# Perceiver layer: last attention chunk scaled in PSUM, row maxima in another order and sent by SyncE

## The chip, the cores and the metric

The kernel runs on one core of one Trainium2 chip. The metric is the time of one execution on the device, in microseconds. Engines are named as in the profile: PE is TensorE (PEld its weight loads), DVE is VectorE, ACT is ScalarE, POOL is GpSimd, SP is SyncE, which issues most of the transfers.

## The reference, cut to what matters

One layer with three residual blocks on `x` of shape (2, 512, 512): cross attention to a context of 8192 keys, then causal attention with 16 heads of width 32 from low-rank projections, then a mixture of 16 experts with an attention of its own. The change lies in the second block:

```python
c_q, c_kv = x @ W_dq, x @ W_dkv                      # 512 -> 128
Q, K, V = c_q @ W_uq, c_kv @ W_uk, c_kv @ W_uv       # 16 heads of 32
scores = jnp.einsum('bqhd,bkhd->bhqk', Q, K) / math.sqrt(32)
attn = jax.nn.softmax(jnp.where(causal, scores, -jnp.inf), axis=-1)
out = jnp.einsum('bhqk,bkhd->bqhd', attn, V).reshape(2, 512, 512)
x = x + out @ W_o
```

All is float32. Products of full precision are made from a high and a low half of each operand, in three passes.

## The kernel before

`attention_and_experts` holds the second block and the expert projections. Every engine has its instructions in one written order, and semaphores between them; nothing is planned at run time.

**Heads.** PE's loop runs over k from 0 to 17. In iteration k it makes the six units of probabilities of head k (`unit`: transposed scores, with the negated row maxima as two extra rows of the contraction, and the causal mask added by a product), the eight score tiles of head k + 2 whose row maxima DVE takes (`row` on PE, `row_max` on DVE), and the products with V for one of the 16 pairs of heads and batch (`value`, s = k - 2; each s fills one of two PSUM banks `PV`: 64 rows of unscaled outputs and, in the other 64 rows, the sums of probabilities). Row tile t covers 128 to 512 columns, by t modulo 4; two banks take turns, so a tile waits for the reduction of the tile two before it.

**Row maxima.** When the eight tiles of head h are reduced, PE transposes the maxima (`turn_max`, L1138), ACT negates and rounds them (`max_high`, L1369), DVE makes the low half (`max_low`, L1525), and POOL sends both as single rows into `qk3` (`max_rows`, L972). The first unit of head h waits for both (`max_in`).

**SP's queue.** SP issues three loads per head (`load`, L927, 256 KB each) once the head four before it has made its units. After the loads of heads 10 and 14 stands `spread`: it stores inverse sums to memory (L940), waits until the store has landed (L941), and reads them back broadcast to 32 rows, four transfers (L945). A last `spread` follows the loop.

**Chunks.** The outputs of heads 4c to 4c + 3 form chunk c. For chunks 0 to 2, ACT copies outputs and sums out of PSUM, POOL scales the outputs by the inverse sums that `spread` brought back and splits them into halves (`normalise`, L1015 to L1017). For the last chunk (s = 12 to 15) ACT copies the outputs (L1387), DVE takes the reciprocal of the sums from PSUM (`invert_pair`, L1563), and POOL scales and splits (`normalise_pair`, L1026 to L1028).

**Output projection.** `output(t, chunks)` (L1247) makes tile t from the four chunks, waiting for each chunk's halves; the chunks 0 to 2 of the first four tiles come ahead of their chunk 3, likewise for tiles 4 and 5. Between the projection of tiles 6 and 7 and after it stand the transpositions (L1257) and router logits (L1264) of the third block, then the expert products (L1278), which last to 778 us.

Of the kernel before, what the change touches and what calls it, by code (L numbers as in the profile page):

```python
# [779 lines left out]
def attention_and_experts(nc, T, io):  # L780
# [24 lines left out]
               14: ((1, 2), (1, 3), (1, 4)), 15: ((1, 5), (1, 6), (1, 7))}  # L805
    TURN_AT = 13
    with ExitStack() as ctx:
        m = Mem(nc, ctx)
# [74 lines left out]
        sums_in, inv_ready, spread_in = [m.sem(f"sums_in{i}") for i in range(2)], m.sem("inv_ready"), m.sem("spread_in")  # L883
        late_inv, inv_out, inv_rows = m.sem("late_inv"), m.sem("inv_out"), nc.dram_tensor("inv_rows", (P, P), F32).ap()
        eps_set, scale3_ready = m.sem("eps_set"), m.sem("scale3_ready")
# [30 lines left out]
        with nc.Block() as block:  # L916

            @block.sync
            def _(sp):
# [26 lines left out]

                for h in range(NH):
                    load(h)
                    if h in (10, 14):
                        spread((h - 10) // 4)  # L950
                spread(2)
# [14 lines left out]
            def _(pool):  # L966
                link = chained(pool, pool_step)
                def max_rows(h):
                    j = h % HC
                    pool.wait_ge(max_lo, h + 1)  # L970
                    for i in range(2):
                        pool.dma_start(qk3[j][3 * DK + i:3 * DK + i + 1, 0].bitcast(F32),  # L972
                                       mrow[h % 2][i][:].bitcast(F32)).then_inc(max_in[j], 16)

                pool.wait_ge(T["weights_in"], T["weights_total"])
# [43 lines left out]

                def normalise_pair(s):  # L1020
                    pair, b = divmod(s, B)
                    c, at = pair // 2, slice(2 * (pair % 2) * DK, (2 * (pair % 2) + 2) * DK)
                    pool.wait_ge(o_split, 2 * (DC - 1) + s - LAST)
                    pool.wait_ge(o_copied, s + 1)
                    pool.wait_ge(late_inv, s - LAST + 1)
                    link(pool.tensor_tensor(oT[at, c, side(b)], oT[at, c, side(b)], hb[at, s % 2], ALU.mult))  # L1026
                    link(pool.tensor_copy(oThi[at, c, side(b)], oT[at, c, side(b)]))
                    pool.tensor_tensor(oTlo[at, c, side(b)], oT[at, c, side(b)], oThi[at, c, side(b)].bitcast(F32),  # L1028
                                       ALU.subtract).then_inc(o_split, 1)
# [12 lines left out]
                pool.wait_ge(o_split, 2 * (DC - 1) + NS - LAST)  # L1042

# [18 lines left out]
            def _(pe):  # L1062
# [60 lines left out]

                def row(h, t):
                    j, b, q = h % HC, t // QT, t % QT
                    n = h * NT + t
                    if t == 0:
# [3 lines left out]
                    pe.matmul(ps[:, ROW + t % 2, 0:(q + 1) * P], qk3[j][0:3 * DK, 0, t * P:(t + 1) * P],  # L1131
                              qk3[j][0:3 * DK, 1, b * S:b * S + (q + 1) * P], start=True, stop=True).then_inc(row_ready, 1)
# [22 lines left out]
                def value(pair, b, tiles):  # L1155

                    s = pair * B + b
                    if 0 in tiles:
                        if s == 0:
                            pe.wait_ge(val_copied, NT)  # L1160
                            pe.wait_ge(qk_lo, NG)
                        pe.wait_ge(p_ready, (2 * pair + 1) * NU + (b + 1) * 3)
                        if s >= 2:
                            pe.wait_ge(o_copied, s - 1)
# [29 lines left out]
                for n in range(NG):  # L1194
                    group(n)
                    if n % 2:
                        val(n // 2)
                    for h, t in ROWS_AT.get(n, ()):
                        row(h, t)
                    if n == TURN_AT:  # L1200
                        turn_max(0)
# [4 lines left out]
                for k in range(NH + 2):  # L1206
                    def rows(*ts):
                        if k + AHEAD < NH:
                            for t in ts:
                                row(k + AHEAD, t)  # L1210

# [20 lines left out]
                    rows(4)  # L1232
                    units(3)
                    rows(5)
# [5 lines left out]
                def output(t, chunks):  # L1240
# [3 lines left out]
                    for d in chunks:  # L1244
                        pe.wait_ge(o_split, B * d + t // QT + (3 if d == DC - 1 else 1))
# [52 lines left out]
                output(6, range(DC))  # L1298
                pe.wait_ge(o_copied, NS)
                pe.wait_ge(late_inv, NS - LAST)  # L1300
                turn(0)
# [38 lines left out]
            def _(act):  # L1340
# [38 lines left out]
                def outputs(s):  # L1379
# [3 lines left out]
                    if s == 0:  # L1383
                        act.wait_ge(wo_split, 1)
                    if pair // 2 == SPREAD_IN[0]:
                        act.wait_ge(o_split, B)
# [51 lines left out]
                for k in range(NH + 2):  # L1438
                    for u in range(NU if k < NH else 0):
                        probs(k, u)  # L1440
                        if u == 1 and k + 1 < NH:
                            max_high(k + 1)
                        if u == 2 and k >= 2:
                            outputs(k - 2)
                        if u == 3 and 2 <= k < LAST + 2:
                            sums(k - 2)
                    if k == NH:
                        act.activation(primed[:, 0:1], varp[:, NT - 1:NT], ACT.Sqrt).then_inc(colsq_copied, 1)
                    if k >= NH:
                        outputs(k - 2)  # L1450
                act.wait_ge(colsq_ready, 1)
# [20 lines left out]
            def _(dve):  # L1472
# [40 lines left out]

                def row_max(h, t):
                    n = (t % QT + 1) * P
                    if t == 0 and h >= 2:
                        dve.wait_ge(max_turned, h - 1)
                    dve.wait_ge(row_ready, h * NT + t + 1)
                    dve.tensor_tensor_reduce(out=ps[:, ROW + t % 2, 0:n], in0=ps[:, ROW + t % 2, 0:n], in1=tri[:, S - n:S],  # L1519
                                             scale=1.0, scalar=LOWEST, op0=ALU.add, op1=ALU.max,  # L1520
# [18 lines left out]
                for n in range(NG):  # L1539
                    group_lo(n)  # L1540
                    for h, t in ROWS_AT.get(n, ()):
                        row_max(h, t)
                    if n == TURN_AT:
                        max_low(0)
# [6 lines left out]
                for h in range(2, NH):  # L1551
                    row_max(h, 0)
                    row_max(h, 1)
                    max_low(h - 1)
                    for t in range(2, NT):
                        row_max(h, t)
                        if t == 2 and h in (8, 12):
                            invert((h - 8) // 4)
                def invert_pair(s):
                    pair = s // B  # L1560
                    v0, l0 = 2 * (pair % 2) * DK, (2 - 2 * (pair % 2)) * DK
                    dve.wait_ge(pv_ready, s + 1)
                    dve.reciprocal(hb[v0:v0 + 2 * DK, s % 2], ps[l0:l0 + 2 * DK, PV + s % 2]).then_inc(late_inv, 1)  # L1563

                max_low(NH - 1)
                invert(2)
                for s in range(LAST, NS):
                    invert_pair(s)

# [363 lines left out]
```

## Time and profile before

| | |
|---|---|
| three runs | 901.78 us median (899.08 to 902.01) |
| profiled execution | 901.04 us, of which the span from the first to the last instruction is 899.2 us |
| busy: PE / PEld | 854.2 us (95%) / 713.5 us (79%) |
| busy: DVE / POOL / ACT | 458.3 (51%) / 299.5 (33%) / 241.7 us (27%) |
| mean granted clock of TensorE | 0.984 |

The span is that of one core. PE's matmuls are pipelined, so its busy share is near its limit without being a peak rate; the idle time of the other engines costs nothing by itself. A clock of 1.00 is the full 2.4 GHz, 0.50 is 1.2 GHz.

### The profile page before, as it was taken

To read this page: it belongs to the slowest core of one execution; us is meant where nothing else is said; L and a number is where in the kernel's file an instruction comes from. 1 tells how busy PE (TensorE), PEld (TensorE's weight loads), DVE (VectorE), ACT (ScalarE), POOL (GpSimd) and SP (SyncE) were. 2 spreads that over 40 slices of the span, in tenths; PEclk is the share of its full clock that TensorE was granted. 3 is DMA by queue.
4 is the path that set the end of the run, shared out by engine and by line. 5 is a ranking of instruction groups with operands and counts; after the bars stand their busy time and mean duration, and the time that the engine had idled before them with its cause. 6 is when DMAs were issued, how large, how long until landed. Compare 5 with 4: busy or idle time off the path is not lost. (4 is left out here: it accounts for less than half of the span.)

```text
span 899.2 us, 13393 instructions
## 1 busy us (share of the span) xinstructions
PE 854.2 (95%) x4707; PEld 713.5 (79%) x4707; DVE 458.3 (51%) x995; ACT 241.7 (27%) x516; POOL 299.5 (33%) x258
## 2 busy tenths in 40 slices
PE   6888999999998998999998999999999999899997
PEld 5667888888886765565556899999999999777885
DVE  5945444444444848676562662233222333267777
ACT  4332323232322275565531700000000000133221
POOL 0009722333203021234377333533533533012333
PEclk9999999999999999999998989999999999999999
DMA  8233211111100115656332103122121110000001
GB/s 336 97 106 106 59 59 48 58 47 58 47 0 3 47 28 125 131 114 138 86 89 57 56 1 94 47 76 64 47 90 50 47 58 0 1 1 10 14 24 48
DMA packets 49179, 57.73 MB, mean 64 GB/s; under 512 B 4776, under 2 KB 33392, under 8 KB 48624
## 3 DMA queue, kind: packets, MB, share of 16 engines
q1 hardware_dynamic: 47344, 56.99, 21.7%
q8 instruction: 25, 0.41, 0.2%
q0 software_dynamic: 1792, 0.19, 0.2%
q14 instruction: 18, 0.15, 0.1%
HBM read 42.25 MB, written 2.15 MB: 49 GB/s over the span
## 5 line engine op out<-in xcount | busy, mean ns | idle before, releaser
L1644 DVE SCALAR_TENSOR_TENSOR acc<-ps,w,acc 128x384 f32<-128x384 f32 x120 | 74.2, 619 | 173.4 <-PE ps L1278 173.4
L1278 PE MATMUL ps<-expert_hi,head_qkT 128*128 128x384 f32 x512 | 132.4, 339 | 0.0
L1278 PE MATMUL ps<-Wv_hi,head_qkT 128*128 128x384 f32 x512 | 130.4, 336 | 0.0
L1278 PEld LDWEIGHTS ps<-expert_hi,head_qkT 128*128 128x128 f32 x512 | 93.8, 191 | 0.0
L1278 PEld LDWEIGHTS ps<-Wv_hi,head_qkT 128*128 128x128 f32 x512 | 92.6, 188 | 0.0
L1278 PE MATMUL ps<-expert_lo,head_qkT 128*128 128x384 f32 x256 | 86.5, 338 | 0.0
L1278 PE MATMUL ps<-Wv_lo,head_qkT 128*128 128x384 f32 x256 | 86.0, 336 | 0.0
L1861 DVE SCALAR_TENSOR_TENSOR x<-ps,w,x 128x512 f32<-128x512 f32 x96 | 68.3, 750 | 19.6 <-PE ps L1766 19.6
L1519 DVE CUSTOM_DVE_ANT_0 ps<-ps,tri 128x128 f32<-128x128 f32 (+3 forms) x128 | 62.6, 504 | 29.5 <-PE ps L1131 29.4
L1776 ACT COPY qkT<-ps 128x512 f32<-128x512 f32 x4 | 2.2, 596 | 253.7 <-PE ps L1717 253.7
L539 ACT ACTIVATE probs<-probs,shift 128x512 f32<-128x512 f32 x32 | 23.3, 727 | 142.9 <-DVE shift L728 142.9
L434 PE MATMUL ps<-ctx_hi,probsT_hi 128*128 128x512 f32 x128 | 53.2, 416 | 3.7 <-issue 3.0
L1766 PE MATMUL ps<-O_hi,y_outT_hi 128*128 128x512 f32 x128 | 53.5, 418 | 2.0 <-ACT aside L1804 0.8
L413 PE MATMUL ps<-ctxT_hi,g_hi 128*128 128x512 f32 x128 | 50.6, 395 | 1.6 <-DVE ctxT_lo L714 1.6
L1131 PE MATMUL ps<-qk 96*128 96x128 f32 (+3 forms) x128 | 47.0, 375 | 5.0 <-DVE head_max L1519 4.0
L724 DVE CUSTOM_DVE_ANT_0 probs<-ps,mask_bias 128x512 f32<-128x512 f32 x32 | 22.1, 691 | 57.5 <-PE ps L413 57.5
L434 PE MATMUL ps<-ctx_lo,probsT_hi 128*128 128x512 f32 x128 | 51.1, 399 | 0.0
L413 PE MATMUL ps<-ctxT_hi,g_lo 128*128 128x512 f32 x128 | 51.0, 398 | 0.0
L434 PE MATMUL ps<-ctx_hi,probsT_lo 128*128 128x512 f32 x128 | 50.7, 396 | 0.0
L1766 PE MATMUL ps<-O_lo,y_outT_hi 128*128 128x512 f32 x128 | 50.5, 395 | 0.0
L1766 PE MATMUL ps<-O_hi,y_outT_lo 128*128 128x512 f32 x128 | 50.4, 394 | 0.0
L413 PE MATMUL ps<-ctxT_lo,g_hi 128*128 128x512 f32 x128 | 50.4, 393 | 0.0
(312 smaller groups left out, 1897.6 us busy)
## 6 DMA issues: line engine op xcount, KB each, us to landing
qk<-head_qkT SPq DMA_DIRECT2D x48, 256.0 KB, 4.4
ctx_raw<-in_ctx_dram SPq DMA_DIRECT2D x10, 1024.0 KB, 5.3
expert_raw<-in_qp_dram SPq DMA_DIRECT2D x16, 256.0 KB, 3.2
expert_raw<-in_kp_dram SPq DMA_DIRECT2D x16, 256.0 KB, 3.8
expert_raw<-in_vp_dram SPq DMA_DIRECT2D x16, 256.0 KB, 4.1
expert_out_raw<-in_op_dram SPq DMA_DIRECT2D x16, 256.0 KB, 2.6
x<-in_x_dram SPq DMA_DIRECT2D x2, 1024.0 KB, 11.1
mask_rows_a<-in_mask_dram SPq DMA_DIRECT2D x2, 1024.0 KB, 13.7
```

Of the source, the lines that this page charges most:

```text
L413: ins = pe.matmul(ps[:, SCORE + u % 2], a[:, d, tile(u)], b[:, s, d], start=n == 0, stop=n == 3 * DC - 1)
L434: ins = pe.matmul(ps[:, PV + u % 2], a[:, u % 2, k * P:(k + 1) * P], b[:, s, k], start=n == 0, stop=n == 3 * KC - 1)
L539: act.activation(p[:, u % 2], p[:, u % 2], ACT.Exp, bias=shift[:, u, bass.ds(r, 1)], scale=1.0, accum_out=rsum[:, u, bass.ds(r, 1)]).then_ ...
L724: dve.tensor_tensor_reduce(out=p[:, u % 2], in0=ps[:, SCORE + u % 2], in1=bias[:, u % QT], scale=1.0, scalar=LOWEST, op0=ALU.add, op1=ALU.max,
L1131: pe.matmul(ps[:, ROW + t % 2, 0:(q + 1) * P], qk3[j][0:3 * DK, 0, t * P:(t + 1) * P], qk3[j][0:3 * DK, 1, b * S:b * S + (q + 1) * P], sta ...
L1278: ins = pe.matmul(ps[:, YBANK[t], 0:Q3], a[:, d, tile(t)], b[j][:, d], start=i == 0, stop=i == 3 * DC - 1)
L1519: dve.tensor_tensor_reduce(out=ps[:, ROW + t % 2, 0:n], in0=ps[:, ROW + t % 2, 0:n], in1=tri[:, S - n:S], scale=1.0, scalar=LOWEST, op0=AL ...
L1644: dve.scalar_tensor_tensor(out=y[:, t], in0=ps[:, YBANK[t], 0:Q3], scalar=w[:, t, bass.ds(r * 2 + (j - 2), 1)], in1=y[:, t], op0=ALU.mult, ...
L1766: ins = pe.matmul(ps[:, UNIT + n % 3], a[:, t], b[:, e], start=i == 0, stop=i == 2)
L1776: act.copy(qkT[:, which, b * S:(b + 1) * S], ps[:, UNIT + which]).then_inc(qk_copied, 1)
L1861: dve.scalar_tensor_tensor(out=x[:, t], in0=ps[:, UNIT + n % 3], scalar=w[:, t, e:e + 1], in1=x[:, t], op0=ALU.mult, op1=ALU.add).then_inc ...
```

## The change

Three edits in the second block.

1. *Last chunk.* `outputs`, `invert_pair` and `normalise_pair` no longer handle s = 12 to 15. DVE's new `late(s)` takes the reciprocal of the sums and multiplies the outputs in place in PSUM; ACT's new `late_high(s)` rounds them into the high half; DVE subtracts to make the low half. PE waits for `late_split` where it waited for `o_split` of chunk 3, `o_copied` and `late_inv`.
2. *Order of the rows.* The eight row tiles of a head go in the order 0, 3, 7, 2, 6, 1, 5, 4, that is 128, 512, 512, 384, 384, 256, 256, 128 columns. `turn_max` moves ahead by one unit, `max_high` by one exponential on ACT, `max_low` by one reduction on DVE; the values are spread more finely between the rows.
3. *Transfers of the maxima.* `max_rows` is issued by SP, for head h ahead of the loads of head h + 3, instead of by POOL. `spread` now follows the loads of heads 11 and 15.

```diff
+    ORDER = (0, 3, 7, 2, 6, 1, 5, 4)
...
-                for h in range(NH):
+                def max_rows(h):
+                    j = h % HC
+                    sp.wait_ge(max_lo, h + 1)
+                    for i in range(2):
+                        sp.dma_start(qk3[j][3 * DK + i:3 * DK + i + 1, 0].bitcast(F32),
+                                     mrow[h % 2][i][:].bitcast(F32)).then_inc(max_in[j], 16)
+
+                for h in range(HC):
                     load(h)
-                    if h in (10, 14):
-                        spread((h - 10) // 4)
+                max_rows(0)
+                for h in range(1, NH):
+                    max_rows(h)
+                    if h + HC - 1 < NH:
+                        load(h + HC - 1)
+                    if h in (8, 12):
+                        spread((h - 8) // 4)
                 spread(2)
...
-                max_rows(0)
                 for k in range(1, NH):
-                    max_rows(k)
                     if 3 <= k < LAST + 3:
                         sums(k - 3)
...
-                for s in range(LAST, NS):
-                    normalise_pair(s)
-                pool.wait_ge(o_split, 2 * (DC - 1) + NS - LAST)
+                pool.wait_ge(o_split, 2 * (DC - 1))
...
                         if s >= LAST + 2:
-                            pe.wait_ge(late_inv, s - 1 - LAST)
+                            pe.wait_ge(late_split, s - 1 - LAST)
...
                     units(0)
                     rows(0)
+                    if k + 1 < NH:
+                        turn_max(k + 1)
                     units(1)
                     rows(1)
-                    if k + 1 < NH:
-                        turn_max(k + 1)
-                    values(0, 1)
+                    values(0)
                     rows(2)
+                    values(1)
+                    rows(3)
                     units(2)
-                    rows(3)
-                    values(2, 3)
+                    values(2)
                     rows(4)
+                    values(3)
                     units(3)
...
+                def late_high(s):
+                    pair, b = divmod(s, B)
+                    at = slice(2 * (pair % 2) * DK, (2 * (pair % 2) + 2) * DK)
+                    act.wait_ge(late_scaled, s - LAST + 1)
+                    act.copy(oThi[at, DC - 1, side(b)], ps[at, PV + s % 2]).then_inc(late_hi, 1)
...
-                        if u == 1 and k + 1 < NH:
+                        if u == 0 and k + 1 < NH:
                             max_high(k + 1)
-                        if u == 2 and k >= 2:
+                        if u == 2 and 2 <= k < LAST + 2:
                             outputs(k - 2)
+                        if u == 0 and k - 3 >= LAST:
+                            late_high(k - 3)
...
-                def invert_pair(s):
-                    pair = s // B
+                def late(s):
+                    pair, b = divmod(s, B)
                     v0, l0 = 2 * (pair % 2) * DK, (2 - 2 * (pair % 2)) * DK
+                    at = slice(v0, v0 + 2 * DK)
                     dve.wait_ge(pv_ready, s + 1)
-                    dve.reciprocal(hb[v0:v0 + 2 * DK, s % 2], ps[l0:l0 + 2 * DK, PV + s % 2]).then_inc(late_inv, 1)
+                    link(dve.reciprocal(hb[at, s % 2], ps[l0:l0 + 2 * DK, PV + s % 2]))
+                    dve.tensor_tensor(ps[at, PV + s % 2], ps[at, PV + s % 2], hb[at, s % 2], ALU.mult).then_inc(late_scaled, 1)
+                    dve.wait_ge(late_hi, s - LAST + 1)
+                    dve.tensor_tensor(oTlo[at, DC - 1, side(b)], ps[at, PV + s % 2], oThi[at, DC - 1, side(b)].bitcast(F32),
+                                      ALU.subtract).then_inc(late_split, 1)
```

## Rows read from the trace of the kernel before

**Rows 1.** Waits, 352 to 530 us: who waited for whom, total us, times, longest.
```profile
PEld ps L1149 <- DMA qk<-max_row_lo: 6.6, 5, 2.0
```

**Rows 2.** Timeline of PE in the heads: start us, us, instruction, idle before.
```profile
397.91 0.28 PE L1138 MATMUL ps<-ident,head_max 128*8 128x128 f32 x1
...
403.27 0.39 PE L1149 MATMUL ps<-qk 98*128 98x512 f32 x1
...
404.51 0.27 PE L1138 MATMUL ps<-ident,head_max 128*8 128x128 f32 x1
...
410.67 0.50 PE L1149 MATMUL ps<-qk 98*128 98x512 f32 x1 [0.65 <-DMA qk<-max_row_lo]
...
411.86 0.27 PE L1138 MATMUL ps<-ident,head_max 128*8 128x128 f32 x1
...
425.88 0.27 PE L1138 MATMUL ps<-ident,head_max 128*8 128x128 f32 x1
...
432.58 0.50 PE L1149 MATMUL ps<-qk 98*128 98x512 f32 x1 [1.18 <-DMA qk<-max_row_lo]
...
433.54 0.27 PE L1138 MATMUL ps<-ident,head_max 128*8 128x128 f32 x1
...
441.76 0.27 PE L1138 MATMUL ps<-ident,head_max 128*8 128x128 f32 x1
...
454.00 0.61 PE L1149 MATMUL ps<-qk 98*128 98x512 f32 x1 [1.45 <-DMA qk<-max_row_lo]
```

**Rows 3.** Timeline of SP, 396 to 406 us: start us, us, issues.
```profile
396.67 1.94 SPq L927 DMA_DIRECT2D qk<-head_qkT  x3
398.66 1.24 SPq L940 DMA_DIRECT2D inv_rows<-head_sums_inv  x1
403.31 1.72 SPq L945 DMA_DIRECT2D acc<-inv_rows  x4
```

**Rows 4.** DMA issues at 354.5 to 356, 396.6 to 400, 456.2 to 459.5: last, us to landing.
```profile
qk<-max_row_lo POOLq DMA_DIRECT2D x1, 4.0 KB, 1.6
...
qk<-head_qkT SPq DMA_DIRECT2D x3, 256.0 KB, 4.7
...
inv_rows<-head_sums_inv SPq DMA_DIRECT2D x1, 16.0 KB, 4.6
...
qk<-max_row_lo POOLq DMA_DIRECT2D x1, 4.0 KB, 3.5
...
acc<-inv_rows SPq DMA_DIRECT2D x4, 128.0 KB, 2.7
inv_rows<-head_sums_inv SPq DMA_DIRECT2D x1, 16.0 KB, 1.4
```

**Rows 5.** Windows: length, then PE, PEld, DVE, ACT, POOL busy, clock, DMA share, GB/s.
```profile
433.54:440.13 6.59, 6.59 (x48) 3.17 (x47) 3.16 (x14) 2.46 (x7) 1.03 (x2) 0.74 0.77 186
...
478.73:484.96 6.23, 6.23 (x15) 4.88 (x16) 3.52 (x9) 1.41 (x3) 5.57 (x5) 0.50 0.00 1
```

**Rows 6.** Timeline of PE from the last value products to the first logits.
```profile
462.99 0.59 PE L1174 MATMUL ps<-latent_weights,v 128*32 128x512 f32 x1
...
465.28 1.07 PE L1286 MATMUL ps<-simsq,ones 128*128 128x16 f32 x8
466.20 0.71 PE L1247 MATMUL ps<-Wv_hi,head_qkT 128*128 128x512 f32 x2
...
478.73 1.22 PE L1247 MATMUL ps<-Wv_hi,head_qkT 128*128 128x512 f32 x2 [4.03 <-POOL head_qkT L1028]
...
496.26 0.26 PE L1264 MATMUL ps<-sim_halves,head_qkT 128*128 128x32 f32 x1
```

**Rows 7.** Timeline of DVE: the first reciprocal of the last chunk.
```profile
452.64 3.36 DVE L1563 RECIPROCAL head_sum_rows<-ps 64x512 f32<-64x512 f32 x1
```

**Rows 8.** Instructions of DVE by line, 445 to 500: count, busy us, mean ns, idle before.
```profile
L1572 DVE TENSOR_TENSOR x<-ps,x 128x512 f32<-128x512 f32 x5 | 3.4, 682 | 10.3 <-PE ps L1247 10.3
```

**Rows 9.** Instructions of ACT by line, 364 to 452 us, the same columns.
```profile
L1387 ACT COPY acc<-ps 64x512 f32<-64x512 f32 x13 | 7.6, 582 | 7.0 <-PE ps L1174 7.0
```

More of the change, by code:

```diff
@@ L883, in attention_and_experts @@
         sums_in, inv_ready, spread_in = [m.sem(f"sums_in{i}") for i in range(2)], m.sem("inv_ready"), m.sem("spread_in")
-        late_inv, inv_out, inv_rows = m.sem("late_inv"), m.sem("inv_out"), nc.dram_tensor("inv_rows", (P, P), F32).ap()
+        late_scaled, late_hi, late_split = m.sem("late_scaled"), m.sem("late_hi"), m.sem("late_split")
+        inv_out, inv_rows = m.sem("inv_out"), nc.dram_tensor("inv_rows", (P, P), F32).ap()
         eps_set, scale3_ready = m.sem("eps_set"), m.sem("scale3_ready")
@@ L967, in _ @@
                 link = chained(pool, pool_step)
[L968 to L973, printed above, removed]
                 pool.wait_ge(T["weights_in"], T["weights_total"])
@@ L1018, in normalise @@
                                        ALU.subtract).then_inc(o_split, 1)
[L1020 to L1029, printed above, removed]
-                max_rows(0)
                 for k in range(1, NH):
-                    max_rows(k)
                     if 3 <= k < LAST + 3:
@@ L1122, in val, with row @@
                     ins.then_inc(val_ready, 1)
-                def row(h, t):
+                def row(h, i):
+                    t = ORDER[i]
                     j, b, q = h % HC, t // QT, t % QT
-                    n = h * NT + t
-                    if t == 0:
+                    n = h * NT + i
+                    if i == 0:
                         pe.wait_ge(qk_in[j], (h // HC + 1) * LOADS)
@@ L1130, in row @@
                         pe.wait_ge(row_read, n - 1)
-                    pe.matmul(ps[:, ROW + t % 2, 0:(q + 1) * P], qk3[j][0:3 * DK, 0, t * P:(t + 1) * P],
+                    pe.matmul(ps[:, ROW + i % 2, 0:(q + 1) * P], qk3[j][0:3 * DK, 0, t * P:(t + 1) * P],
                               qk3[j][0:3 * DK, 1, b * S:b * S + (q + 1) * P], start=True, stop=True).then_inc(row_ready, 1)
@@ L1162, in value @@
                         pe.wait_ge(p_ready, (2 * pair + 1) * NU + (b + 1) * 3)
-                        if s >= 2:
-                            pe.wait_ge(o_copied, s - 1)
+                        if 2 <= s:
+                            pe.wait_ge(o_copied, min(s - 1, LAST))
                             pe.wait_ge(l_copied, min(s - 1, LAST))
                         if s >= LAST + 2:
-                            pe.wait_ge(late_inv, s - 1 - LAST)
+                            pe.wait_ge(late_split, s - 1 - LAST)
                     v0, l0 = 2 * (pair % 2), 2 - 2 * (pair % 2)
@@ L1197, in _ @@
                         val(n // 2)
-                    for h, t in ROWS_AT.get(n, ()):
-                        row(h, t)
+                    for h, i in ROWS_AT.get(n, ()):
+                        row(h, i)
                     if n == TURN_AT:
@@ L1206, in _, with rows @@
                 for k in range(NH + 2):
-                    def rows(*ts):
+                    def rows(*some):
                         if k + AHEAD < NH:
-                            for t in ts:
-                                row(k + AHEAD, t)
+                            for i in some:
+                                row(k + AHEAD, i)
                     def units(*us):
@@ L1244, in output @@
                     for d in chunks:
-                        pe.wait_ge(o_split, B * d + t // QT + (3 if d == DC - 1 else 1))
+                        if d == DC - 1:
+                            pe.wait_ge(late_split, t // QT + 3)
+                        else:
+                            pe.wait_ge(o_split, B * d + t // QT + 1)
                         for k, (a, b) in enumerate(halves):
@@ L1298, in _ @@
                 output(6, range(DC))
-                pe.wait_ge(o_copied, NS)
-                pe.wait_ge(late_inv, NS - LAST)
+                pe.wait_ge(late_split, NS - LAST)
                 turn(0)
@@ L1449, in _ @@
                     if k >= NH:
-                        outputs(k - 2)
+                        late_high(k - 3)
+                late_high(NS - 1)
                 act.wait_ge(colsq_ready, 1)
@@ L1512, in group_lo, with row_max @@
                                       qkT[:, 2 * which, c, side(half)].bitcast(F32), ALU.subtract).then_inc(qk_lo, 1)
-                def row_max(h, t):
+                def row_max(h, i):
+                    t = ORDER[i]
                     n = (t % QT + 1) * P
-                    if t == 0 and h >= 2:
+                    if i == 0 and h >= 2:
                         dve.wait_ge(max_turned, h - 1)
-                    dve.wait_ge(row_ready, h * NT + t + 1)
-                    dve.tensor_tensor_reduce(out=ps[:, ROW + t % 2, 0:n], in0=ps[:, ROW + t % 2, 0:n], in1=tri[:, S - n:S],
+                    dve.wait_ge(row_ready, h * NT + i + 1)
+                    dve.tensor_tensor_reduce(out=ps[:, ROW + i % 2, 0:n], in0=ps[:, ROW + i % 2, 0:n], in1=tri[:, S - n:S],
                                              scale=1.0, scalar=LOWEST, op0=ALU.add, op1=ALU.max,
@@ L1540, in _ @@
                     group_lo(n)
-                    for h, t in ROWS_AT.get(n, ()):
-                        row_max(h, t)
+                    for h, i in ROWS_AT.get(n, ()):
+                        row_max(h, i)
                     if n == TURN_AT:
@@ L1552, in _ @@
                     row_max(h, 0)
-                    row_max(h, 1)
                     max_low(h - 1)
-                    for t in range(2, NT):
-                        row_max(h, t)
-                        if t == 2 and h in (8, 12):
+                    for i in range(1, NT):
+                        row_max(h, i)
+                        if i == 2 and h in (8, 12):
                             invert((h - 8) // 4)
-                def invert_pair(s):
-                    pair = s // B
+                def late(s):
+                    pair, b = divmod(s, B)
                     v0, l0 = 2 * (pair % 2) * DK, (2 - 2 * (pair % 2)) * DK
+                    at = slice(v0, v0 + 2 * DK)
                     dve.wait_ge(pv_ready, s + 1)
-                    dve.reciprocal(hb[v0:v0 + 2 * DK, s % 2], ps[l0:l0 + 2 * DK, PV + s % 2]).then_inc(late_inv, 1)
+                    link(dve.reciprocal(hb[at, s % 2], ps[l0:l0 + 2 * DK, PV + s % 2]))
[3 more added lines that the diff above has]
+                                      ALU.subtract).then_inc(late_split, 1)
                 max_low(NH - 1)
@@ L1567, in _ @@
                 for s in range(LAST, NS):
-                    invert_pair(s)
+                    late(s)
                 def add_out(t):
```

2 lines of the change are left out of this document (removed).

## The prediction

> **What bounds the kernel now.** I read the page first (PE is busy for 95% of the span), then the waits of the attention heads, then PE's timeline there, because only work or idle time on PE can move the end. In the loop over the 16 heads PE's instructions repeat with a period: from one transposition of the maxima to the next 397.91 to 404.51, so 6.6 us [rows 2]. Nothing but PE itself sets those 6.6 us. What is added to them comes from late maxima: five times a head's first unit waits for its two rows of maxima [rows 1], and the reader is to see where in the timeline the longer ones fall (0.65, 1.18 and 1.45 us) and what they do to the next transposition: 404.51 to 411.86 is 7.35, 425.88 to 433.54 is 7.66, and 433.54 to 441.76 is 8.22 us with no stall in it [rows 2]. The last is the clock: in 433.54 to 440.13 the granted clock is 0.74 on average [rows 5], part of it at 1.2 GHz, after the idle 1.18 us. The other place is the tail, the output projection: PE starts it at 466.20, stands idle for 4.03 us until 478.73 for GpSimd's last subtraction, and then works until 484.96 at 0.50, the 1.2 GHz level [rows 5, 6].
>
> **The tail: the last chunk in PSUM.** Removed: GpSimd's twelve instructions (multiply, cast, subtract, four times) that PE waits for at 478.73. Put in their place, for each of four quarters: DVE reciprocal, DVE multiply in PSUM, ACT cast, DVE subtract, strictly one after another, since DVE waits for ACT's cast before it goes on. Reciprocal 3.36 [rows 7]. Multiply and subtract 0.68 each by the DVE add that reads PSUM and SBUF [rows 8]; the trace has no multiply of 64 rows that writes to PSUM, and I bound it by nothing below and twice that above. Cast 0.58, by ACT's copy of the same shape [rows 9]. Four hand-overs of 0.05, an estimate. One step is 5.5 us.
> Step one starts where the first reciprocal stands, 452.64 [rows 7], and step two ends at 463.65. The bank of the fourth quarter is free only then, so PE's last value products start there; they take 462.99 to 465.28, 2.3 us, and the column sums 0.9 more to 466.20 [rows 6]. From 466.20 to the first logits at 496.26 are 30.06 us; without the idle 4.03 and without half of the 6.23 us at 0.50, 3.1, they are 22.9. So the logits start at 463.65 + 2.3 + 0.9 + 22.9 = 489.8, 6.5 us earlier. Step three ends at 469.2 and step four at 474.7: PE asks for them at some 475 and 481 (36 products after the new start, 54 after it), so both are covered by the products of the first three chunks; without that cover each late us would be paid in full. Against it: PE now idles some 2.5 us ahead of the last value products, and the clock may fall as after the idle 1.18 us, which cost 8.22 - 6.60 = 1.6. I take half, 0.8 to 0.9. The tail gives **-5.6 us** (-4.8 to -6.5). The stall at 454.00 is swallowed by it: the chain of DVE, not PE, sets the start there.
> Behind ACT's first new cast, which waits for DVE until 456.7, stand five exponentials of head 15 and behind them PE's units 4 and 5; that delay of about 1 us ends before the wait for step two does, so it costs nothing extra.
>
> **The order of the row maxima.** The same eight products and reductions, the small ones now first and last; the transposition of the maxima moves ahead by one unit and the cast on ACT by one exponential, so the maxima are ready some 0.6 us earlier. PE can now wait at the transposition for the last, small reduction, where before it waited at the second row for the last, large one. I count both as equal: 0.
>
> **The transfers of the maxima on SP.** Removed: 32 issues on GpSimd, and with them the delays from GpSimd's own products (stalls of 1.18 and 1.45). The lengthened periods go back to 6.6: -0.75 - 1.06 - 1.62 = **-3.4 us**. Added: 32 issues on SP, 0.4 us each by SP's four small ones in 1.72 [rows 3], and what they are moved past counts. Ordinarily SP has issued a head's three loads by 1.9 us into the head (396.67 to 398.61), just when the maxima are ready; they then have until 6.6 us to land. But after the loads of heads 11 and 15 stands a scatter of the inverse sums, and the maxima of heads 9 and 13 come behind it. Rows 3 show that sequence once in the kernel before, with only loads behind it: loads from 396.67, store of the inverses from 398.66, then SP waits for that store to land, and its four reads end at 403.31 + 1.72 = 405.03, 8.4 us after the first load. The store took 4.6 us to land behind loads, against 1.4 without [rows 4]. The first load goes out with the head's first unit (403.27 is the same 1.24 us ahead of its transposition as 396.67 is of 397.91 [rows 2, 3]). So the maxima of heads 9 and 13 are issued 8.4 and 8.8 us into the head and are wanted at 6.6.
> Landing: alone 1.6 after issue, among loads 3.5 [rows 4], so at 10.4 to 12.3; the four reads ahead of them take 2.7 from an issue at 7.9 [rows 4], and I put the maxima just behind those, at 10.8, nearest to the undisturbed row since no load runs then. PE, which has nothing else in its queue, stands for 10.8 - 6.6 = 4.2 us, twice: **+8.4 us** (3.8 to 5.7 each). After an idle 4.03 us the low clock cost 3.1, after 1.18 it cost 1.6; I take 2.4 for each: **+4.8 us** (0 to 3.1 each). The next loads are late too, but have a head's time to spare.
> The Trainium skill speaks against the move (DMA: Bandwidth & Descriptors, section Queues, rings and completion order): each issuing engine has its own ring on every DMA engine, served in turn, and taken in order within a ring. By that SP's maxima would always stand behind the loads, where GpSimd's own ring is served between them. The row only half agrees: GpSimd's maxima took 3.5 among loads against 1.6 alone [rows 4], so the own ring did not spare them; what the rule would cost is the third rival. The same page's Specifications give SP's path some 0.4 us less latency than GpSimd's; by that the sum would be 0.8 lower.
>
> **Sum.** -5.6 - 3.4 + 8.4 + 4.8 = +4.2 us on the profiled execution's own 901.04 (span 899.2): 905.2. Its 901.04 lies 0.7 below the median 901.78. About 0.3%, 2.7 us, is what a measurement tells from no change.
>
> **Rivals.**
> *Within 0.3%, 901.5:* the two stalls come, but the clock falls briefly or not at all. With 1.6 at each and none in the tail: -6.5 - 3.4 + 8.4 + 3.2 = +1.7; with none at all -1.5. For it: after the idle 1.18 us the clock rose again within the head; against it: after 4.03 us it stayed low for 6.23 [rows 5].
> *Faster, 893:* the scatter's store lands as fast as it did alone, 1.4 instead of 4.6. SP is then free 3.2 us earlier, the stalls shrink to 1.0 and the clock stays: 2.0 - 3.4 - 6.5 = -7.9. From this point it decides: tail and gone stalls give -9.0, so the two stalls with their clock must cost less than 9.0 - 2.7 = 6.3, some 3.1 each. For it: the last scatter; against it: in the one like case loads were in flight, as they will be.
> *Slower still, 908:* SP's ring lets the maxima land after the loads at every head. The third load is issued 1.3 into the head and lands 4.7 later, at 6.0; the store behind it landed at 398.66 + 4.6 = 403.3, 0.6 after that, at 6.6. With 0.25 more in eleven heads: +2.8, so 908.0. Against it: 512-byte rows, not a store to memory.
>
> **Chances.** Forecast 0.38, the third rival 0.12: slower 0.50. Within 0.3%: 0.30. Faster: 0.20. The faster case is left out of the range. Below, the stalls at 3.8 without any slow clock give -6.5 - 3.4 + 7.6 = -2.3, so 898.7; above, stalls of 5.7, 3.1 of clock each and a tail of -4.8 give +9.4, so 910.4. The range is 898 to 910.5.
>
> **What would show it.** PE's first unit of heads 9 and 13 waiting about 4 us for the maxima, with SP's issues of them just after the scatter's reads, and slow products behind it; no stall at heads 12 and 15; four steps of 5.5 us on DVE, the last value products at step two's end, the output projection without a gap. Wrong if the maxima of head 9 are issued before 6 us into head 8, if PE still waits in the output projection, or if other heads start to wait for maxima.

## The result, and the profile after

The changed kernel takes 913.47 us (median; 912.67 to 918.18) against 901.52 us of the kernel before on the same chip: a ratio of 1.0147 with a 95% interval of 1.0127 to 1.0167. It is slower, as forecast, but by 12 us where 4.2 were forecast, and above the range. The profiled execution took 913.07 us, with a span of 911.1 us.

The waits of the heads, 352 to 530 us, after (columns as in [rows 1]):

```profile
PEld ps L1142 <- DMA qk<-max_row_lo: 7.0, 2, 3.6
PE ps L1142 <- DMA qk<-max_row_lo: 6.8, 2, 3.5
PE ps L1167 <- DVE head_qkT L1571: 2.6, 1, 2.6
```

The five small waits for the maxima of [rows 1] are gone and two large ones have come. Where they fall is seen in PE's timeline; the first units (now L1142) of heads 4, 5, 9, 10, 13 and 14, and then the tail:

```profile
379.74 0.44 PE L1142 MATMUL ps<-qk 98*128 98x512 f32 x1
...
387.09 0.47 PE L1142 MATMUL ps<-qk 98*128 98x512 f32 x1
...
420.34 0.80 PE L1142 MATMUL ps<-qk 98*128 98x512 f32 x1 [3.51 <-DMA qk<-max_row_lo]
...
429.66 0.47 PE L1142 MATMUL ps<-qk 98*128 98x512 f32 x1
...
455.64 0.50 PE L1142 MATMUL ps<-qk 98*128 98x512 f32 x1 [3.26 <-DMA qk<-max_row_lo]
...
464.14 0.47 PE L1142 MATMUL ps<-qk 98*128 98x512 f32 x1
...
480.79 1.03 PE L1167 MATMUL ps<-latent_weights,v 128*32 128x512 f32 x1 [2.58 <-DVE head_qkT L1571]
...
484.48 1.06 PE L1284 MATMUL ps<-simsq,ones 128*128 128x16 f32 x8
485.39 0.71 PE L1245 MATMUL ps<-Wv_hi,head_qkT 128*128 128x512 f32 x2
...
508.25 0.26 PE L1262 MATMUL ps<-sim_halves,head_qkT 128*128 128x32 f32 x1
```

Three things are to be read. Heads 9 and 13 start late (the stalls of 3.51 and 3.26), and the head after each is long: 420.34 to 429.66 is 9.32, 455.64 to 464.14 is 8.50. The tail is shorter: from the output projection's start to the first logits are 508.25 - 485.39 = 22.86 us with no gap, where [rows 6] had 30.06. And a thing that no step of the prediction holds: an ordinary head without any stall takes 387.09 - 379.74 = 7.35 us instead of 6.6 [rows 2]. From head 4 on such heads take 7.05 to 7.35; heads 6 and 10, in which DVE also inverts the sums of a chunk, take 7.99 and 8.18.

SP's timeline at the first scatter, to be laid beside [rows 3]:

```profile
409.42 1.98 SPq L929 DMA_DIRECT2D qk<-head_qkT  x3
411.44 1.31 SPq L942 DMA_DIRECT2D inv_rows<-head_sums_inv  x1
415.59 1.71 SPq L947 DMA_DIRECT2D acc<-inv_rows  x4
417.34 0.70 SPq L953 DMA_DIRECT2D qk<-max_row_hi  x1
418.08 0.67 SPq L953 DMA_DIRECT2D qk<-max_row_lo  x1
```

It is the sequence forecast: loads, store, 4.15 us until the store has landed, reads, and only then the maxima of head 9.

DVE's timeline in the tail (multiply L1569 writes to PSUM; idle before and its releaser in brackets):

```profile
469.79 3.36 DVE L1568 RECIPROCAL head_sum_rows<-ps 64x512 f32<-64x512 f32 x1
473.18 0.69 DVE L1569 TENSOR_TENSOR ps<-ps,head_sum_rows 64x512 f32<-64x512 f32 x1
474.52 0.68 DVE L1571 TENSOR_TENSOR head_qkT<-ps,head_qkT 64x512 fp32r<-64x512 f32 x1 [0.65 <-ACT head_qkT L1388]
475.23 3.36 DVE L1568 RECIPROCAL head_sum_rows<-ps 64x512 f32<-64x512 f32 x1
...
480.68 3.35 DVE L1568 RECIPROCAL head_sum_rows<-ps 64x512 f32<-64x512 f32 x1
```

Windows of the early heads, of the stretches behind the two stalls and behind the tail's wait (columns as in [rows 5]):

```profile
352.80:369.90 17.10, 16.14 (x74) 11.78 (x74) 10.91 (x40) 6.77 (x15) 0.00 (x0) 0.60 0.46 94
...
418.80:425.60 6.80, 5.26 (x20) 2.38 (x24) 1.74 (x6) 1.24 (x3) 0.00 (x0) 0.50 0.59 120
...
455.64:462.40 6.76, 6.76 (x41) 2.83 (x45) 2.78 (x9) 1.61 (x4) 0.00 (x0) 0.75 0.01 1
...
480.20:487.00 6.80, 6.21 (x47) 3.58 (x48) 6.06 (x5) 0.58 (x1) 4.41 (x4) 0.75 0.09 25
```

The 0.50 is the 1.2 GHz level; it begins within PE's idle 3.51 us. The two 0.75 hold that level for half of their length. The first row, before any stall, has it for most of its length too (0.60); in the kernel before the same stretch was at 1.00.

**The theory behind the experiments.** The loss has three parts: SP's wait for the store (two stalls and their clock), the finer value products, and something early. Looking at the weight loads of one head after gives the second part a mechanism. PE's weight queue in head 4 (load of a row product inside other 128-column work, of the value products behind a row product, of a row product behind value products, and of the value products again):

```profile
380.93 0.19 PEld L1124 LDWEIGHTS ps<-qk 96*128 96x128 f32 x1
381.37 0.11 PEld L1167 LDWEIGHTS ps<-latent_weights,v 128*32 128x32 f32 x1 [0.24 <-issue]
...
382.36 0.19 PEld L1124 LDWEIGHTS ps<-qk 96*128 96x128 f32 x1 [0.84 <-issue]
382.79 0.11 PEld L1167 LDWEIGHTS ps<-latent_weights,v 128*32 128x32 f32 x1 [0.25 <-issue]
```

The first load lies ahead of its product (which begins at 380.99). The others come only when the products before them are through: PE's row product and its weight load both stand at 382.36. So at each change between products with 32 weight columns (values) and with 128 (rows, units) a load is not done ahead. The two loads take 0.19 and 0.11 us, together 0.30, which is taken as an estimate of what a pair of changes costs; experiments 5 and 9 measure it. The change put row products between the blocks of values, four blocks in a head where there were two, in the twelve heads that have both kinds. Two pairs more would be 0.6 us in such a head. The Trainium skill has a rule for it (TensorEngine Tiling (Array Packing), section Key Properties): "Mode switching requires drain". The trace agrees in that no load goes ahead over a change; whether a drain or the late load is what costs, it does not tell. The rivals: the new order of the rows, with the early transposition, is what costs; or the finer values make the rows wait for DVE's reductions; or SP's ring holds the maxima back.

### The profile page after: what moved, and what is told of

It is laid out like the page before. It is cut to its first block and busy times, and to the rows that moved or that the text cites. A ratio compares the mean times of both kernels' runs of the same rounds, so it can differ in the third digit from the quotient of the medians.

```text
span 911.1 us, 13381 instructions
## 1 busy us (share of the span) xinstructions
PE 865.2 (95%) x4707; PEld 715.2 (78%) x4707; DVE 465.3 (51%) x1003; ACT 240.4 (26%) x516; POOL 270.5 (30%) x214
## 5 line engine op out<-in xcount | busy, mean ns | idle before, releaser
L1124 PE MATMUL ps<-qk 96*128 96x128 f32 (+3 forms) x128 | 52.0, 414 | 5.3 <-DVE head_max L1524 4.5
L1124 PEld LDWEIGHTS ps<-qk 96*128 96x128 f32 x128 | 26.3, 207 | 37.7 <-DVE head_max L1524 20.7
L1142 PE MATMUL ps<-qk 98*128 98x512 f32 (+3 forms) x128 | 43.5, 384 | 7.9 <-DMA qk<-max_row_lo 6.8
```

What stands on the lines that cost most here:

```text
L1124: pe.matmul(ps[:, ROW + i % 2, 0:(q + 1) * P], qk3[j][0:3 * DK, 0, t * P:(t + 1) * P], qk3[j][0:3 * DK, 1, b * S:b * S + (q + 1) * P], sta ...
L1142: pe.matmul(ps[:, UNIT + g, col:col + wide], qk3[j][:, 1, k0:k0 + P], qk3[j][:, 0, k0:k0 + wide], start=col == 0, stop=False, skip_group_c ...
```

## The experiments

Each ratio is to the kernel before, run on the same chip beside it (its median there 900.78 to 901.22), with a 95% interval.

**1. The changed kernel with the value products in pairs again.**

```
-                    values(0)
-                    rows(2)
-                    values(1)
-                    rows(3)
+                    values(0, 1)
+                    rows(2)
                     units(2)
-                    values(2)
+                    rows(3)
+                    values(2, 3)
                     rows(4)
-                    values(3)
```

> The changed kernel (913.5 us), but with the value products in two blocks of two key tiles again, as in the kernel before; the new row order, the early transposition and the maxima on SP stay. Theory A (each further change between the 32-column value products and the full-width row products costs PE some 0.3 us, two more of them in twelve heads): the ordinary head falls from 7.3 to 6.6 us, the time to 905 to 907 us. Theory B (the early transposition waits for DVE's last reduction, and that lengthens the head): nothing falls, 912 to 914 us, and the ordinary head stays at 7.2 to 7.4.

Measured: 906.63 us, 1.0064 (1.0042 to 1.0086), 6.8 below the changed kernel. PE's first units of heads 4, 5, 9 and 13:

```profile
379.82 0.45 PE L1142 MATMUL ps<-qk 98*128 98x512 f32 x1
...
386.49 0.44 PE L1142 MATMUL ps<-qk 98*128 98x512 f32 x1
...
417.14 0.50 PE L1142 MATMUL ps<-qk 98*128 98x512 f32 x1 [3.86 <-DMA qk<-max_row_lo]
...
449.56 0.79 PE L1142 MATMUL ps<-qk 98*128 98x512 f32 x1 [3.89 <-DMA qk<-max_row_lo]
```

The ordinary head is back at 6.67 with the new order still there. The stalls have grown from 3.5 and 3.3 to 3.9: a longer head had covered part of them.

**2. The changed kernel with GpSimd issuing the maxima again,** and the scatter back behind the loads of heads 10 and 14:

```
-                    if h in (8, 12):
-                        spread((h - 8) // 4)
+                    if h in (10, 14):
+                        spread((h - 10) // 4)
...
                 for k in range(1, NH):
+                    max_rows(k)
```

> The changed kernel, but with the maxima issued by GpSimd and the scatter behind the loads of heads 10 and 14, as before; the last chunk in PSUM, the row order and the finer values stay. If the two stalls of 3.5 and 3.3 us with the slow clock behind them are the price of SP's queue: both go, 901 to 905 us. If the maxima would be late anyway (a longer head, a later transposition): stalls of the same length stay, 911 us or more. Ordinary heads should stay at 7.1 to 7.4 us by either theory A or B.

Measured: 901.60 us, 1.0015 (0.9987 to 1.0044), 11.9 below the changed kernel. No head waits at 9 or 13 (7.56 and 6.97 us to their first units, ordinary 7.05 to 7.34), and no stretch at 1.2 GHz is left between 400 and 510 us. The move to SP as it was made costs 11.9 us.

**3. The changed kernel with the old row order** and the transposition, with its cast and its low half, back in the old place; the four single value blocks stay:

```
-    ORDER = (0, 3, 7, 2, 6, 1, 5, 4)
+    ORDER = tuple(range(NT))
...
                     rows(0)
-                    if k + 1 < NH:
-                        turn_max(k + 1)
                     units(1)
                     rows(1)
+                    if k + 1 < NH:
+                        turn_max(k + 1)
```

> The changed kernel, but with the row tiles in the old order and the transposition of the maxima (and its cast and its low half) in their old places; the finer values and the maxima on SP stay. Theory A (changes between value and row products): the ordinary head stays at 7.1 to 7.4 us, 912 to 915 us. Theory B (the order and the early transposition): it falls to 6.6, 905 to 907 us. The slow clock from 354 to 367 us should go if the new order of the first rows causes it, which alone would be worth 2 to 3 us.

Measured: 914.73 us, 1.0158 (1.0111 to 1.0204). First units of heads 5 and 6:

```profile
390.11 0.40 PE L1142 MATMUL ps<-qk 98*128 98x512 f32 x1
...
397.30 0.40 PE L1142 MATMUL ps<-qk 98*128 98x512 f32 x1
```

7.19 us without the new order: the rival that blames the order falls.

**4. The kernel before with the last chunk scaled in PSUM, and nothing else.**

```
-                for s in range(LAST, NS):
-                    normalise_pair(s)
...
+                    link(dve.reciprocal(hb[at, s % 2], ps[l0:l0 + 2 * DK, PV + s % 2]))
+                    dve.tensor_tensor(ps[at, PV + s % 2], ps[at, PV + s % 2], hb[at, s % 2], ALU.mult).then_inc(late_scaled, 1)
```

> The kernel before (901.5 us) with the last chunk scaled in PSUM alone: old row order, values in pairs, maxima from GpSimd. By the forecast's term, confirmed by the stretch from head 14 to the first logits (49.1 us before, 44.1 after): 5 us faster, 896 to 897 us. If the gain in that stretch needs the stall of head 15 to be gone too (which GpSimd still causes here): 898 to 899 us.

Measured: 895.61 us, 0.9952 (0.9925 to 0.9979), -5.3 us. Its last value products start at 463.39 (463.65 was worked out). That these agree so well is in part luck, as DVE's first two steps show:

```profile
449.80 3.36 DVE L1564 RECIPROCAL head_sum_rows<-ps 64x512 f32<-64x512 f32 x1
...
457.83 3.36 DVE L1564 RECIPROCAL head_sum_rows<-ps 64x512 f32<-64x512 f32 x1 [2.62 <-PE ps L1164]
```

The first step begins 2.84 us earlier than in the kernel before, and DVE then stands 2.62 us for PE ahead of the second; the forecast had them back to back.

**5. The kernel before with four single value blocks, and nothing else** (the reverse of the diff of experiment 1).

> The kernel before (901 us) with one edit: the value products in four single blocks between the row products, as in the changed kernel; all else old. Theory A (each added change between value and row products costs some 0.3 us): the ordinary head goes from 6.6 to 7.2 us, the time to 907 to 909 us. Theory C (the finer values cost only together with the new row order): the head stays at 6.6 to 6.7, 901 to 902 us.

Measured: 906.66 us, 1.0071 (1.0042 to 1.0100), +5.4 us. First units of heads 5 and 6:

```profile
384.67 0.40 PE L1149 MATMUL ps<-qk 98*128 98x512 f32 x1
...
391.88 0.39 PE L1149 MATMUL ps<-qk 98*128 98x512 f32 x1
```

7.21 against 6.6: the cost comes back by itself, +0.61 a head. Twelve heads of that make 7.3, more than the 5.4; in its trace the stretches at 1.2 GHz that the kernel before has at 433.8 and 454.2 us are missing, which may be the rest. The view of the waits puts 31.1 us of idle time of PE's weight queue down to DVE here (340 to 530 us; 9.4 in the kernel before), which is the second rival. The rows do not bear it out: of the 112 row tiles of heads 2 to 15, 19 start within 0.12 us of the end of the reduction that they wait for, against 20 in the kernel before. In the head shown these reductions ended 1.2, 1.7 and 1.4 us before the rows that stand between values.

**6. The kernel before with one value block** of all four tiles, so one pair of changes fewer:

```
-                    values(0, 1)
+                    values(0, 1, 2, 3)
                     rows(2)
                     units(2)
                     rows(3)
-                    values(2, 3)
                     rows(4)
```

> The kernel before (901 us) with the value products of a head in one block of four key tiles, that is one change there and back fewer than before. Theory A: the ordinary head falls by 0.3 us to 6.3, the time to 896 to 898 us. Rival (two blocks are already free of it, and the longer block starves DVE and ACT): 901 us or more, with waits of PE for DVE's row maxima.

Measured: 905.33 us, 1.0032 (1.0015 to 1.0048): slower, where counting changes alone gives a gain. The wait of PE's weight queue for DVE in the waits of 372 to 400 us:

```profile
PEld ps L1131 <- DVE head_max L1518: 4.8, 12, 1.0
```

PE's timeline, the first units of heads 5 and 6:

```profile
384.86 0.39 PE L1149 MATMUL ps<-qk 98*128 98x512 f32 x1
...
391.78 0.40 PE L1149 MATMUL ps<-qk 98*128 98x512 f32 x1
```

The head takes 6.92. In the kernel before the same wait over the same stretch was 1.2 us in 4 times. While PE is in the long block, DVE runs out of rows; afterwards the rows stand close together, and with two banks for them each waits for the reduction two before it. The count of experiment 5 bears this out: here 45 of the 112 row tiles start within 0.12 us of the reduction that they wait for. So a saved pair of changes (0.3) is more than lost again to DVE; that DVE alone makes up the difference is argued.

**7. The changed kernel with GpSimd issuing the scatter** (store, wait, four reads); the maxima stay on SP:

```
-                    if h in (8, 12):
-                        spread((h - 8) // 4)
-                spread(2)
...
                 for k in range(1, NH):
+                    if k in (8, 12):
+                        spread((k - 8) // 4)
```

> The changed kernel (913.5 us) with the scatter of the inverse sums (store, wait, four reads) issued by GpSimd; the maxima stay on SP, behind the loads, the values stay fine. If the stalls of heads 9 and 13 come from SP's wait inside the scatter: none left, 900 to 903 us. If they come from SP's ring (maxima landing behind whatever stands ahead of them): stalls of 1 us or more stay at heads 9 and 13 or elsewhere, 905 us or more.

Measured: 901.62 us, 1.0004 (0.9986 to 1.0022), 11.9 below the changed kernel. GpSimd's timeline, its store and reads of the first scatter:

```profile
411.73 0.54 POOL L1017 DMA_DIRECT2D inv_rows<-head_sums_inv  x1
415.99 1.93 POOL L1022 DMA_DIRECT2D acc<-inv_rows  x4 [3.73 <-DMA inv_rows<-head_sums_inv]
```

PE's timeline, the first units of heads 8, 9, 12 and 13:

```profile
410.08 0.45 PE L1142 MATMUL ps<-qk 98*128 98x512 f32 x1
...
417.42 0.47 PE L1142 MATMUL ps<-qk 98*128 98x512 f32 x1
...
439.62 0.45 PE L1142 MATMUL ps<-qk 98*128 98x512 f32 x1
...
446.96 0.48 PE L1142 MATMUL ps<-qk 98*128 98x512 f32 x1
```

The same 4 us pass until the store has landed, but now it is GpSimd that stands there with nothing urgent behind it. Both heads take 7.34, which is an ordinary head of this kernel. The maxima go out on SP's queue behind the loads as in the changed kernel. So it was the wait in front of them that cost the 11.9, and not the queue; the two stalls and the low clock behind them make 10.2 of it in the trace of the changed kernel.

**8. The good parts together:** last chunk in PSUM, maxima on SP, scatter on GpSimd as in experiment 7, values in pairs, old row order.

> The parts that are held to gain, together: last chunk in PSUM, maxima on SP, scatter on GpSimd, values in two blocks and the row order as before. From the chunk alone (895.6 us) less the stalls at heads 12 and 15 that GpSimd's own products cause: 891 to 894 us. If SP's slower issue among loads makes the maxima late in ordinary heads: 895 us or more, with small stalls at many heads.

Measured: 892.11 us, 0.9906 (0.9870 to 0.9942): faster than both kernels. Its ordinary head takes 6.59 us. Against experiment 4, which has the maxima on GpSimd, it gains 3.5 us, with intervals that overlap.

**9. The kernel before with three value blocks,** so one pair of changes more:

```
-                    values(2, 3)
+                    values(2)
                     rows(4)
+                    values(3)
```

> The kernel before with the value products in three blocks (tiles 0 and 1, then 2, then 3) in place of two: one more change between value products and row products in every head that has both. Theory A (each pair of changes costs PE some 0.3 us): half of what four blocks cost in the kernel before (5.6 us), so some +2.5 to +3.5 us, 904 us, with an ordinary head of 6.9 us. Rival (the cost of four blocks comes from where the single blocks fall against DVE's reductions): no such half; within 1 us of before or all of the 5.6.

Measured: 906.44 us, 1.0059 (1.0042 to 1.0075). First units of heads 5 and 6:

```profile
384.97 0.40 PE L1149 MATMUL ps<-qk 98*128 98x512 f32 x1
...
391.85 0.40 PE L1149 MATMUL ps<-qk 98*128 98x512 f32 x1
```

6.88 a head, half way between 6.59 and 7.21, as one pair of changes should give. The whole kernel does not halve: +5.7 us by the medians, +3.8 by the profiled execution's span (903.0 against 899.2), so 2.5 to 3.5 was missed. Twelve heads at 0.29 make 3.5. What the medians have beyond that stays open; this kernel has two stretches at 1.2 GHz in the heads (at 364.7 and 429.6 us, 3.4 us each), and experiment 5 has none.

**10. The last chunk in PSUM with the new row order,** values in pairs, maxima on GpSimd (experiment 4 with one line and the place of the transposition changed):

```
+    ORDER = (0, 3, 7, 2, 6, 1, 5, 4)
```

> The kernel before with the last chunk in PSUM and the new order of the rows (with the early transposition); value products in two blocks, the maxima issued by GpSimd. Beside the last chunk alone (895.6) it prices the order by itself. The prediction's step (equal): 895 to 896.5. If the order makes or lengthens the early slow clock around 353 to 370 us: 2 to 3 us more, some 898. If the earlier maxima take away GpSimd's late ones: 1 to 2 us less.

Measured: 897.89 us, 0.9962 (0.9944 to 0.9980), 2.3 above experiment 4, with intervals that overlap.

**11. Experiment 8 with the new row order.**

> The best version so far (last chunk in PSUM, maxima on SyncE, the scatter on GpSimd, two blocks of value products) with the new order of the rows in place of the old one. If the order is worth nothing: 892 us as with the old order, ordinary head 6.59 us. If the order lengthens the early slow clock: 894 to 895, with a slow stretch near 355 to 365 us over 3.4 us long.

Measured: 893.03 us, 0.9916 (0.9891 to 0.9942), 0.9 above experiment 8. The window of the early heads in experiment 8, and one ahead of the changed code:

```profile
280.00:290.00 10.00, 7.51 (x31) 6.08 (x32) 4.97 (x12) 2.36 (x3) 7.57 (x15) 0.83 0.05 7
...
352.80:369.90 17.10, 14.67 (x91) 9.26 (x89) 11.48 (x45) 8.23 (x18) 0.00 (x0) 0.90 0.46 95
```

The same windows here:

```profile
280.00:290.00 10.00, 7.43 (x39) 5.99 (x39) 5.54 (x13) 3.04 (x5) 7.36 (x14) 1.00 0.05 7
...
352.80:369.90 17.10, 16.81 (x63) 12.19 (x63) 9.90 (x37) 6.61 (x14) 0.00 (x0) 0.50 0.46 94
```

With the new order the clock is at 1.2 GHz from 352.8 for 17 us (so too in experiment 10), with the old order for 3.4 us. In the trace head 3 then starts 2.8 us later than in the kernel before, against 1.7 in experiment 8. That does not show the order as the cause: the two executions already differ ahead of the changed code, in the clock from 280 to 290 us and in the start of the first row product (338.60 in experiment 8, 337.23 here). In the medians the order is not told from nothing: +0.9 and +2.3 with pairs, and in experiment 3 taking it away gave +1.3.

## Why the prediction was right or wrong

**The step that failed: the row order, "I count both as equal: 0".** The count took the eight products and reductions, found the same work, and did not look at what stands between them. The same edit breaks the values from two blocks into four, and each pair of changes more costs 0.3 us in a head, on the engine that is the bound. It measured +5.4 us alone (experiment 5) and 6.8 inside the change (experiment 1), where 0 was counted. It was not the order nor the early transposition (experiment 3). Part by part, each kernel against the one with one part less: the last chunk -5.3 (experiment 4), the row order +2.3 (experiment 10, not clear of noise), the maxima on SP +8.7 (experiment 1), the finer values +6.8 (the changed kernel), some 12.5 us where 12.0 were measured. Without the finer values, experiment 1 stands at +5.7, near the forecast's +4.2.

**The transfers on SP: right in mechanism; how close the size came is partly luck.** With the values in pairs the move costs +8.7 (experiment 1 against 10), where -3.4 + 8.4 + 4.8 = +9.8 was forecast. In the changed kernel it measured +11.9 (experiments 2 and 7). Head 8 began at 409.32. The two rows of maxima, forecast at 8.4 and 8.8 us into the head, went out at 417.34 and 418.08, 8.0 and 8.8 into it; PE could start head 9 at 420.34 - 409.32 = 11.0, where 10.8 was forecast. That the stalls are 3.5 and 3.3 and not 4.2 is the first error again: the head they are counted from had become 7.2 instead of 6.6, and with pairs they are 3.9. The clock behind them cost 9.32 - 7.2 = 2.1 and 8.50 - 7.2 = 1.3, together 3.4 of the 4.8. So stalls and clock came to 10.2 where 13.2 was forecast, and the -3.4 did not come at all in this kernel (experiment 7 against 2: 0.0): from 400 us on PE waits 0.77 us for maxima in experiment 2, where it waited 3.46 in the kernel before, so the longer heads already hide most of GpSimd's delay. These two errors offset each other. What the rest of the 11.9, 1.7 us, is was not found.

**What the move was worth without the wait.** The prediction put -3.4 on freeing the maxima from GpSimd's products. With the values in pairs, experiment 8 against experiment 4 gives -3.5 with intervals that overlap, and experiment 11 against 10, the same move with the new row order, -4.9 with intervals that do not. With the finer values it is the 0.0 above.

**The tail: right.** Forecast -5.6, measured -5.3 alone. In the changed kernel, steps of DVE forecast at 5.5 are 475.23 - 469.79 = 5.44 and 5.45; the multiply into PSUM, bounded by 0 and 1.4, took 0.69; the projection's 22.9 are 22.86; PE waits 2.58 ahead of the last value products where 2.5 was forecast, and the clock falls there, too: the products take 3.7 us instead of 2.3, 1.4 where 0.8 to 0.9 was taken.

**A reading that was off.** It is not PE alone that sets the 6.6 us of an ordinary head: in most heads of the kernel before one row tile starts right after DVE's reduction (at 397.69 PE's weight queue had waited 0.27 us for it). No term of the sum hangs on that.

**The rivals.** "Within 0.3%" put 3.2 us on the clock behind the stalls and none in the tail; measured are 3.4 and 1.4. At the stalls it was nearer than the forecast's 4.8, and its time failed by the same missing term. "Faster" needed the store to land in 1.4 us; it landed in 4.15 and 3.74, near the 4.6. The third, SP's queue holding the maxima at every head, is refuted: in experiment 7 they follow the loads on SP and ordinary heads, 9 and 13 among them, don't wait. By the rule of the Trainium skill (DMA: Bandwidth & Descriptors, section Queues, rings and completion order) the own ring of GpSimd should have been the better place. No run shows that: experiments 2 and 7, 901.60 and 901.62, are equal, and experiments 8 and 11, with the maxima on SP, are below 4 and 10. The 0.8 us that the prediction works out from that page's latencies is not told apart by any run.

**Left open.** The early 1.2 GHz stretch between 353 and 379 us. It is absent in the kernel before and in experiment 5, 3.4 us long in 4, 6, 8 and 9, 6.8 in 1, some 13.6 in the changed kernel and in 2 and 3, and 17.1 in 7, 10 and 11. Each of these lengths comes from one execution; over the executions of one kernel the mean clock differs (0.975 to 0.989 in the kernel before), so a part may be chance. In experiments 1, 3, 4, 6, 8 and 9 it begins at 363 to 365 us, within or up to 2 us behind a wait of 1.7 us of head 2's first unit for its maxima, but the kernel before and experiment 5 have the same wait and no slow stretch behind it. In the five kernels where it begins at 353 or 354 that wait is absent. What sets it off was not settled. The measured parts, some 12.5 us, leave nothing for it by the end; why is not shown.

## What to carry to other kernels

On an engine that is the bound, count the changes of shape between neighbouring instructions as well as the instructions: interleaving row and value products more finely cost 0.3 us for each pair of changes in each of twelve heads, at the same work. Before a short, urgent transfer is moved to another queue, look for waits inside what already stands there; the wait of one scatter cost 11.9 us, and moving that scatter, not the transfer, brought the gain. A change of several parts should be timed part by part: the first part (-5.3) and, with the values in pairs, the move without its wait (-3.5 and -4.9) were good, and together they give 892.1 us.

## What the runs showed of the hardware

A DMA issue on SP took longer right behind a head's loads: behind the scatter's reads, the two of the maxima took 0.70 and 0.67 us (above), right behind a head's loads in experiment 7 they took 1.1 to 1.5. What makes the difference was not tested. PE loaded weights ahead of the running product inside work of one width, and not over a change between 32 and 128 weight columns; a pair of such changes cost 0.29 us (experiment 9) and 0.31 (half of experiment 5). Fewer changes are not always better: one block of values starved DVE and cost 0.33 us a head.
